# One signed sine product of 512 elements in place of two of 256 on GpSimd, in the rotation of queries and keys

**Profiler page.** One profiled execution on the slowest core, in us unless ns is written; L12 is line 12 of the kernel. 1 busy time (PEld: TensorE's weight loads), 2 busy tenths in 40 slices (PEclk: granted clock), 3 DMA queues, 4 the chain that ended last, 5 costly groups with the idle time before them and its releaser, 6 DMA issues. The chain is left out here.

```text
span 3128.1 us, 48838 instructions
## 1 busy us (share of the span) xinstructions
PE 2449.2 (78%) x13688; PEld 1437.5 (46%) x13688; DVE 2214.6 (71%) x3855; ACT 1185.4 (38%) x2079; POOL 1564.6 (50%) x2146
## 2 busy tenths in 40 slices
PE   7887699999999999578885777776467774879644
PEld 4554243434434444156654655554245542755322
DVE  6776687878878788156551999999959996224535
ACT  2332166666666666445551222222111110431113
POOL 6777233333333333333320487888706776247762
PEclk9988699999999999889996999888578887889767
DMA  4544433333333332222325011111033323974215
GB/s 137 182 161 164 127 96 96 108 91 104 108 89 107 103 100 82 65 65 81 90 64 196 14 41 41 40 40 44 24 96 118 99 74 91 339 257 143 60 38 162
DMA packets 295092, 323.39 MB, mean 103 GB/s; under 512 B 56707, under 2 KB 242553, under 8 KB 292854
## 3 DMA queue, kind: packets, MB, share of 16 engines
q1 hardware_dynamic: 273654, 287.04, 29.5%
q0 software_dynamic: 21248, 33.95, 3.6%
HBM read 221.94 MB, written 122.69 MB: 110 GB/s over the span
## 5 line engine op out<-in xcount | busy, mean ns | idle before, releaser
L729 DVE TENSOR_REDUCE att_neg<-att_ps_ring 128x1 f32<-128x512 f32 (+3 forms) x1216 | 745.6, 656 | 187.1 <-PE att_ps_ring L631 151.4
L698 ACT ACTIVATE att_probs<-att_ps_t 128x1024 f32<-128x1024 f32 (+3 forms) x768 | 582.2, 808 | 365.7 <-PE att_ps_t L648 361.0
L628 PE MATMUL att_ps_ring<-att_K,att_Q 96*128 96x512 bf16 (+3 forms) x1536 | 455.5, 339 | 30.4 <-DMA att_V<-v_aug 28.3
L648 PE MATMUL att_ps_t<-att_Q,att_K 99*128 99x512 bf16 (+3 forms) x1536 | 357.5, 328 | 19.8 <-issue 14.2
L662 PE MATMUL att_ps_o<-att_probs,att_V 128*32 128x512 f32 (+3 forms) x3072 | 331.5, 504 | 1.7 <-POOL att_probs L605 1.0
L604 POOL TENSOR_TENSOR att_beat<-att_idle 128x1 f32<-128x1 f32 x512 | 100.1, 196 | 418.2 <-ACT att_probs L698 418.0
L628 PEld LDWEIGHTS att_ps_ring<-att_K,att_Q 96*128 96x128 bf16 x1536 | 146.3, 99 | 337.9 <-DVE att_neg L729 227.1
L1266 POOL TENSOR_TENSOR ax_pv<-ax_v,ax_pr 128x2048 f32<-128x2048 f32 x60 | 221.0, 3683 | 15.2 <-DVE ax_o L1532 13.4
L1753 POOL DMA_INDIRECT slots_x<-rt_to_send,rt_to_slot x160 | 188.5, 1178 | 49.4 <-issue 49.4
L605 POOL TENSOR_SCALAR_AFFINE_SELECT att_probs<-att_probs 128x256 f32<-128x256 f32 x512 | 208.2, 407 | 0.2
L631 PE MATMUL att_ps_ring<-att_mask_q,att_identb 128*128 128x128 bf16 x1024 | 205.2, 225 | 0.0
(11 more groups left out here) (249 smaller groups left out, 4708.7 us busy)
## 6 DMA issues: line engine op xcount, KB each, us to landing
q_parts<-qkv_parts SPq DMA_DIRECT2D x64, 384.0 KB, 3.5
att_Q<-q_parts SPq DMA_DIRECT2D x192, 128.0 KB, 2.6
att_K<-q_parts SPq DMA_DIRECT2D x192, 128.0 KB, 2.7
v_aug<-qkv_va SPq DMA_DIRECT2D x16, 1024.0 KB
att_V<-v_aug SPq DMA_DIRECT2D x32, 512.0 KB, 4.5
att_inv_wide<-inv_d SPq DMA_DIRECT2D x32, 512.0 KB
ex_wgu<-fn_expert_gate_up_w_dram SPq DMA_DIRECT2D x64, 256.0 KB, 4.2
qkv_xin<-in_L_attn_x_dram SPq DMA_DIRECT2D x16, 512.0 KB, 6.5
```

What stands on the lines that cost most here:

```text
L628: mm = pe.matmul(bank[:, at * w:(at + 1) * w], Q[s.slot][0:KROWS, j, i * P:(i + 1) * P], K[s.slot][0:KROWS, j, HALF * c:HALF * c + w], sta ...
L648: mm = pe.matmul(ps_t[:, hp, x, 0:w], K[s.slot][0:KROWS + SPLITS, j, kt * P:(kt + 1) * P], Q[s.slot][0:KROWS + SPLITS, j, q0:q0 + w], star ...
L698: act.activation(probs[:, a % BUFS, 2 * hp:2 * hp + 2, 0:w], ps_t[:, hp, :, 0:w], ACT.Exp, scale=SCALE).then_inc(exp_done, 1)
L729: dve.tensor_reduce(neg[:, c, :].rearrange("p (j i) -> p j i", i=KT)[:, heads.start:heads.stop, i], bank[:, 0:len(heads) * w].rearrange("p ...
```

**Old kernel.**

| | us |
|---|---|
| median of 3 runs | 3135.66 |
| lowest and highest | 3126.72 and 3136.13 |
| the profiled execution's time | 3129.52 |
| its span | 3128.1 |

**Computes.**

```python
def _rope(x):
    T, D = (x.shape[-2], x.shape[-1])
    inv_freq = 1.0 / ROPE_THETA ** (jnp.arange(0, D, 2, dtype=jnp.float32) / D)
    freqs = jnp.arange(T, dtype=jnp.float32)[:, None] * inv_freq[None, :]
    emb = jnp.repeat(freqs, 2, axis=-1)
    cos, sin = (jnp.cos(emb), jnp.sin(emb))
    xr = x.reshape(*x.shape[:-1], D // 2, 2)
    x1, x2 = (xr[..., 0], xr[..., 1])
    rot = jnp.stack((-x2, x1), axis=-1).reshape(x.shape)
    return x * cos + rot * sin
B, T, C = x.shape            # 8, 1024, 256; 16 heads of 16
qkv = x @ w_attn + b_attn
q, k, v = jnp.split(qkv, 3, axis=-1)
q, k, v = (heads(q), heads(k), heads(v))
q = _rope(q)
k = _rope(k)
...
x = _layernorm(x + _L0_attn_ref(...)); x = _layernorm(x + _L0_ffn_ref(...))
x = _layernorm(x + _L1_attn_ref(...)); x = _layernorm(x + _L1_ffn_ref(...))
```

**Patch.** GpSimd makes the sine product of a tile with one instruction over all 512 elements. It reads the queries and keys through an access pattern that starts one element in and steps by -1 in each pair, and multiplies by a table that holds -sin and sin side by side. VectorE fills that table once, at the start, with two instructions in place of one. The counts that others wait for go up by one for each tile in place of two.

```diff
--- before.py
+++ after.py
@@ -114,7 +114,7 @@
         m = Scope(nc, ctx, "qkv")
         ident = m.sb("ident", [P, P])
         cos, sin = m.sb("cos", [P, KT, D // 2]), m.sb("sin", [P, KT, D // 2])
-        neg_sin = m.sb("neg_sin", [P, KT, D // 2])
+        both_sin = m.sb("both_sin", [P, KT, D // 2, 2])
         w = m.sb("w", [P, CC, 3 * C])
         b_all = m.sb("b_all", [P, 3 * C])
         xin = [m.sb(f"xin{u}", [P, JT, C]) for u in range(2)]
@@ -231,12 +231,13 @@
         @block.vector
         def _(dve):
             dve.wait_ge(const_in, 16 * CONSTS)
-            dve.tensor_scalar(neg_sin[:, :, :], sin[:, :, :], -1.0, None, ALU.mult).then_inc(sin_set, 1)
+            dve.tensor_scalar(both_sin[:, :, :, 0], sin[:, :, :], -1.0, None, ALU.mult).then_inc(sin_set, 1)
+            dve.tensor_copy(both_sin[:, :, :, 1], sin[:, :, :]).then_inc(sin_set, 1)
             dve.wait_ge(pads_set, 4)
 
             def biased(n, u, j):
                 dve.wait_ge(qk_made, JT * n + j + 1)
-                at_least(dve, by_sin_set, 2 * (JT * n + j - 1))
+                at_least(dve, by_sin_set, JT * n + j - 1)
                 at_least(dve, cos_set, JT * n + j - 1)
                 dve.tensor_tensor(qk[j % 2][:, :], ps_qk[:, j % 2, :], b_all[:, 0:QK], ALU.add).then_inc(qk_set, 1)
                 dve.wait_ge(qk_set, JT * n + j + 1)
@@ -247,7 +248,7 @@
                                   tile.unsqueeze(1).unsqueeze(3).to_broadcast([P, 2 * H, D // 2, 2]), ALU.mult).then_inc(cos_set, 1)
 
             def rotated(n, j):
-                dve.wait_ge(by_sin_set, 2 * (JT * n + j + 1))
+                dve.wait_ge(by_sin_set, JT * n + j + 1)
                 dve.wait_ge(cos_set, JT * n + j + 1)
                 at_least(dve, r_turned, M * n)
                 dve.tensor_tensor(roped[:, j, :], by_cos[j % 2][:, :], by_sin[j % 2][:, :], ALU.add).then_inc(roped_set, 1)
@@ -309,17 +310,16 @@
             pool.wait_ge(pads_set, 2)
             for u in range(2):
                 pool.memset(va[u][:, :, :, D:D + 1], 1.0).then_inc(pads_set, 1)
-            pool.wait_ge(sin_set, 1)
+            pool.wait_ge(sin_set, 2)
 
             def swapped(n, u, j):
 
                 pool.wait_ge(qk_set, JT * n + j + 1)
                 at_least(pool, roped_set, JT * n + j - 1)
-                pairs = qk[j % 2][:, :].rearrange("p (h i two) -> p h i two", i=D // 2, two=2)
-                out = by_sin[j % 2][:, :].rearrange("p (h i two) -> p h i two", i=D // 2, two=2)
-                for odd, angle in enumerate((neg_sin, sin)):
-                    pool.tensor_tensor(out[:, :, :, odd], pairs[:, :, :, 1 - odd],
-                                       angle[:, u * JT + j, :].unsqueeze(1).to_broadcast([P, 2 * H, D // 2]), ALU.mult).then_inc(by_sin_set, 1)
+                pairs = qk[j % 2][:, :]
+                swapped_pairs = bass.AP(pairs.tensor, pairs.offset + 1, [list(pairs.ap[0]), [D, 2 * H], [2, D // 2], [-1, 2]])
+                pool.tensor_tensor(by_sin[j % 2][:, :].rearrange("p (h i two) -> p h i two", i=D // 2, two=2), swapped_pairs,
+                                   both_sin[:, u * JT + j, :, :].unsqueeze(1).to_broadcast([P, 2 * H, D // 2, 2]), ALU.mult).then_inc(by_sin_set, 1)
 
             def third(n, k, u):
                 pool.wait_ge(second_set, M * n + k + 1)
```

**Effect.** The edit hardly moved the run time (+0.5%).

| | before | after |
|---|---|---|
| median, us (8 runs each) | 3132.61 | 3148.06 |
| lowest and highest, us | 3126.72 and 3139.34 | 3143.05 and 3153.27 |
| ratio, 95% interval | | 1.005 (1.0038 to 1.0061) |
| profiled execution, us | 3129.52 | 3153.27 |

The account below looks back on a forecast made before the run. The first stage was taken to be bound by the VectorE and GpSimd chain over four tiles: 3 x 0.5 - 0.63 = 0.9 us a half, 16 halves, +14 us, predicted 3148 us, range 3130 to 3166 us.

Parts of the forecast that it names:

- the chain of VectorE and GpSimd over the four tiles of a half: First stage, 16 halves: this chain sets the stage's time and a longer one lengthens it one for one; TensorE waited 33.4 us.
- the strongest way out: First stage: VectorE's sum goes ahead of the waiting GpSimd product; only 0.63 us at each half's end is saved, about 3126 us.
- The hold: GpSimd's one 512-element product, first stage: takes its turn behind the cosine product, ahead of the sum, for 1.0 to 1.2 us.
- three sums 0.5 us longer each: VectorE in each half of the first stage: three sums wait about 0.5 us longer, no GpSimd work hidden behind the bias sum.
- the last sum's wait of 0.63 us saved: End of each half, first stage: VectorE's last sum no longer waits 0.63 us for its GpSimd product.
- its bounds for the hold: First stage, 16 halves: +8 us at the small end of the hold, +18 us at the large one, around +14 us.

**Why the prediction held.**

**What bounds the stage.** The prediction said that the chain of VectorE and GpSimd over the four tiles of a half sets the first stage, so that a longer chain lengthens it one for one. The runs agree: TensorE's wait for the last sum of a half rose from 33.4 to 45.1 us, and the stage after the barrier starts 15.8 us later, against 15.5 us in the medians (3132.61 to 3148.06 us). With a shorter chain (the cosine product reading PSUM) that wait is 16.9 us, and the last sum of the stage ends 39 us earlier than in the changed kernel, 25 us of it within the halves.

**The main cause.** The kernel became slower because the one long product of GpSimd holds up VectorE's sum until its end. VectorE's cosine product and sum, with both inputs in SBUF, and GpSimd's product run one after the other, each to its end. Before, the order was cosine product, first sine product (0.6 us), sum, and the second sine product (0.6 us) lay beside VectorE's next bias sum, which reads PSUM and isn't stretched. The one product of 512 elements ends 1.12 us after the cosine product, and all of this hold lies ahead of the sum; the sum takes 1.76 us in place of 1.23 us, a tile 3.00 us in place of 2.47 us, and GpSimd then sits idle for 1.23 us. Two instructions of 256 elements with the same signed table and the same backward step brought the kernel to 3127.13 us, level with the kernel before within 0.2% (3130.67 us beside it), so neither the table nor the backward step had cost the time, but the work being one long instruction. That matches the Trainium skill, page "SBUF — State Buffer", section "SBUF: two separate sides", by which a VectorE instruction with two SBUF inputs and a GpSimd instruction that reads SBUF share a pair of ports under an exclusive lock, and whichever starts first keeps it for the whole instruction. The trace agrees: 1.12 us of hold, and the sum's own 0.56 us right behind it.

**The order of the turns.** The prediction named as the strongest way out that the sum gets its turn ahead of the waiting product. It did not. The product starts 0.57 us before the sum does (118.63 and 119.20 us in one half), while the cosine product is still running. That fits turns in the order of asking, but also turns that simply alternate between the engines; no run here separates the two. Made to start behind the sum, with one more wait and the same work, the product no longer stretched any sum (0.68 us), and the kernel took 3137.99 us: 0.3% over the kernel before (interval 0.1 to 0.4%) in place of 0.5%. It isn't the 3126 us of that way out: the last sum of each half then waits 1.44 us for its product, and the cosine product is held up in the sum's place (1.33 us for 0.69 us).

**Who takes turns.** With the cosine product reading PSUM (the bias left out of the cosine term) GpSimd's product took 1.27 us in place of 1.77 us. The same page, section "Who interferes with whom", says that a VectorE instruction with two SBUF inputs contends with a GpSimd instruction that reads SBUF; here both agree, the pair that is stretched (cosine product in SBUF) and the pair that isn't (cosine product from PSUM).

**The sum.** The hold was put at 1.0 to 1.2 us and measured 1.12 us; three sums 0.5 us longer each, measured 0.53 us; the last sum's wait of 0.63 us saved, which it was. For a half this gave 0.9 us, read from one half; the mean over sixteen is 0.80 us, or 12.8 us. The term that was missing is the stretch between halves, held to be unchanged: it grew by 0.13 us a half, 2 us in all. The first bias sum also came 0.6 us later, which the prediction had no term for. With them the sum is 12.8 + 2.0 + 0.6 = 15.4 us, against 14 us forecast and 15.3 us between the ends of the last sums in the traces (299.94 and 315.25 us). That the absolute 3148 us came out to the microsecond is luck: the forecast's own 14 us on its base of 3135.66 us gives 3149.7 us, and that base was 3132.61 us over eight runs. The stated range, 3130 to 3166 us, was also far wider than its bounds for the hold (8 to 18 us more) give.

**What to carry to other kernels.**

Fewer instructions and less busy time on GpSimd (here 35 us less, about 13 us of it work by an estimate from the shortest products, the rest time held up) can make a kernel slower where GpSimd's instructions and VectorE's two-input SBUF instructions alternate: what counts is how long a hold the critical engine finds ahead of it, and what of the other's work lies beside instructions that don't take turns. Before two short instructions are merged, look at the timeline for a neighbour whose duration is stretched (1.23 us for a 0.69 us sum) and ask which of the short ones is hidden. Two ways took the stretch off here. With one operand read from PSUM the kernel took 3105.11 us, but it left the bias out of the cosine term. With GpSimd's start moved behind the sum it took 3137.99 us, still more than with two short instructions (3127.13 us).

**What the runs showed of the hardware beyond that.**

The stage's time went along with TensorE's granted clock. In the kernel whose cosine product read PSUM, the chain was shorter and TensorE waited less for it, and over 20 to 280 us the granted clock was 0.98, against 0.89 before the change and 0.87 after it. The first eight transposes of a half took 1.09 or 1.10 us in all 16 halves of that kernel, but in only 5 of 16 in the changed kernel, where 6 took 1.97 us. One such group came after 1.14 us of idle time at a granted clock of 1.00, another after 2.99 us at 0.52. The idle time alone doesn't sort them: in the kernel before the change, groups that came after 2.96 and 2.98 us of idle time took 1.09 us. What lowered the clock in one half and not in another stays open.

The kernel that read PSUM took 26 us less than the one before the change. Of its 39 us on the first stage of the changed kernel (last sum at 276.22 us, not 315.25 us) 14 us lay between the halves, where nothing had been edited. The faster transposes are the likely cause of these 14 us, which isn't shown, as no run changed the clock alone.
